# One fused block on one core: a key step moved by a slot, routing steps reordered, and waits gathered at the start of the expert stage

## The chip, the core and the metric

The kernel runs on one core of a Trainium2 chip. Its metric is the device time of one execution in microseconds (us); lower is better. The core has a matrix engine (TensorE, PE in the profile, with its weight loads as PEld), VectorE (DVE), ScalarE (ACT), GpSimd (POOL) and SyncE (SP), which here only issues transfers. Each engine works through its own list of instructions in order; between engines there are semaphores: an instruction waits until a counter has reached a value.

## What is computed

The reference is a transformer block with modulation: layer norm, latent attention with 8 heads, a residual, a second layer norm, and a mixture of 8 experts of which each token takes the best one, up to a capacity of 768 tokens per expert. There are 4 batches of 1024 tokens with 256 features.

```python
mod = (_silu(L0_c) @ L0_wmod).reshape(4, 6, 1, -1)
h = _layernorm(x) * (1 + ca) + sa
c_q = h @ W_DQ + b_DQ;  c_kv = h @ W_DKV + b_DKV
q = concat(heads(c_q @ W_UQ + b_UQ), heads(c_q @ W_QR + b_QR))
k = concat(heads(c_kv @ W_UK + b_UK), h @ W_KR + b_KR)
attn = softmax(q @ k.T / sqrt(160))
x = x + ga * ((attn @ v) @ W_O + b_O)
h = _layernorm(x) * (1 + cb) + sb
probs = softmax(h @ router_w.T)           # chosen_e = argmax, chosen_p = max
pos = running count of the tokens of the same expert; kept = pos < 768
y = gelu(buf @ w1 + b1) @ w2 + b2         # per expert, on its kept tokens
x = x + gb * y[chosen_e, pos] * chosen_p * kept
```

## The kernel before

The program has four stages, one after the other: projections into latents (stage one), attention (two), output projection with the second layer norm and routing (three), and the experts (four). Numbers are kept as pairs of 16-bit values, a high part and a low part, and each product is made of two or three matmuls of such parts.

**Attention.** There are 32 heads (4 batches of 8), and for each one eight slots of 128 keys. All engines walk through the same sequence of (p, k), head p and slot k, written out by `slots()`, and in one slot they work for several heads at once. TensorE makes, for halves f = 0 and 1 of 512 queries, the scores of a tile four slots ahead (`scores`, L732) and the products whose row maxima are taken for head p + 2 (`maxima`, L744). In the slots of `KEY_SLOTS` it makes one half of the keys of head p + 3 (`keys`, L752 and L753), and at the end of each slot but the last the value product of tile k of head p (`values`, L773, or L763 in slot 3, where the probabilities are used whole). In slot 7 the value product stands between the two halves.

The two halves of a head's keys go one after the other into one bank, `side_ps`. ScalarE copies the high part out (L802, at the end of the same slot), and VectorE then takes the low part (`keys_low`, L869, at the end of the following slot). TensorE may write the second half when the low part of the first is done (L750). The maxima have three banks, so TensorE waits for the reduction of the third before it (L739); the scores have two banks, emptied by ScalarE's exponentials (L798). GpSimd subtracts the high from the full probability for seven of eight tiles (L839). ScalarE also scales the finished head's output, two tiles in each slot that `NORM_AT` names (L817), and moves sums out in slot 7 (L810).

**Routing stage.** It runs in rounds of one tile of 128 tokens each, in groups g of four (j = 0 to 3). TensorE turns the attention output, projects it (`project`, L1289), turns the normalised tile (`turn`, L1299, `TURN_LAG` rounds later) and makes its logits two rounds after that (L1312). VectorE adds the residual (L1130) and computes the statistics; when eight tiles of a batch are there it chooses experts (`choose`, L1160 on), counts positions, and builds one-hot patterns (`blocks`, `lanes`, L1229) from which TensorE makes the table of tokens by slot (`table`, L1333). `collect` adds the table up (L1236, L1240).

**Expert stage.** Rows of each expert's tokens are gathered by GpSimd's indirect transfers, turned by TensorE (`turn`, L1819) and split into high (ScalarE, L1580) and low (VectorE, L1710). The up-projection of expert e runs in eight groups (L1839), each followed by a GELU (L1594) and a copy (L1614) on ScalarE and a subtraction on VectorE (`low`, L1720); then the down-projection (L1869). Late in each of the first halves ScalarE and VectorE convert the next expert's weights (L1627, L1730). At the start VectorE works out the plan for extra tiles (`plan`); the biases of these tiles (`plan_offsets`) are made after expert 2's up-projection. SyncE writes the gates of batches 2 and 3 to memory as soon as the first rows are there (L1016), and GpSimd's first gather of them waits for that (L1539).

## Time and profile before

| what | value |
|---|---|
| time, median of 3 runs | 916.58 us (914.97 to 918.4) |
| the profiled execution's own time | 914.97 us |
| its span, first to last instruction | 912.8 us |
| TensorE matmuls busy | 830.2 us, 91% of the span |
| VectorE / ScalarE / GpSimd busy | 665.1 / 622.4 / 682.4 us |
| granted TensorE clock, mean | 0.948 of full speed |

A share of busy time is an average over four stages. Matmuls are pipelined, and the profile draws each with its whole latency: 0.38 us for one of 512 columns, though the next can follow 0.22 later. So a nearly full TensorE row may still hide short waits, and the distance between starts tells more than the duration. In a timeline a merged row of several instructions starts with the first of them.

### The profile page before, as it was taken

Reading aid. Unit: us, or ns where it says so; the run is one execution under the profiler, and the core shown is the slowest. Engines: PE = TensorE matmul, PEld = TensorE weight load, DVE = VectorE, ACT = ScalarE, POOL = GpSimd, SP = SyncE. Lnnn points to the kernel's source line nnn. Section 1 sums busy time; section 2 is a strip of 40 time slices with the busy share of each in tenths; the row PEclk is TensorE's granted clock in tenths of the full one; section 3 lists DMA queues with packets and bytes.
Section 4 is the critical chain, followed back from the end, with each engine's and each line's share of the span. In section 5 each row is a group of like instructions: output and inputs, shape, how many; then the busy total and the mean of one; then the engine's idle time right before and its main releaser. Section 6 shows DMA issues by size and latency. Waiting matters only on the chain. (4 is left out here: it accounts for less than half of the span.)

```text
span 912.8 us, 21103 instructions
## 1 busy us (share of the span) xinstructions
PE 830.2 (91%) x8168; PEld 579.5 (63%) x8168; DVE 665.1 (73%) x1286; ACT 622.4 (68%) x1348; POOL 682.4 (75%) x486
## 2 busy tenths in 40 slices
PE   4896999999999999999999989964998899999896
PEld 1452467666667666766766679751665566668785
DVE  3745998988898898898899536976667566753342
ACT  3652588888888888888888847655665665646463
POOL 6106999999999999999999729745876667763641
PEclk9997799999999999999999989955999989999898
DMA  9401000000000000000000026564977877589950
GB/s 279 160 1 36 1 2 2 2 2 2 2 3 2 2 3 2 2 3 2 2 2 3 2 93 219 197 232 135 349 272 271 294 272 278 209 313 410 387 185 1
DMA packets 52277, 105.68 MB, mean 116 GB/s; under 512 B 11855, under 2 KB 42790, under 8 KB 49392
## 3 DMA queue, kind: packets, MB, share of 16 engines
q1 hardware_dynamic: 40386, 62.00, 19.9%
q0 software_dynamic: 9520, 42.10, 12.3%
q8 instruction: 64, 1.05, 0.5%
q10 hardware_dynamic: 2272, 0.24, 0.2%
q14 instruction: 35, 0.29, 0.1%
HBM read 70.39 MB, written 39.34 MB: 120 GB/s over the span
## 5 line engine op out<-in xcount | busy, mean ns | idle before, releaser
L839 POOL TENSOR_TENSOR prob_lo<-prob 128x1024 f16<-128x1024 f32 x218 | 408.4, 1903 | 18.2 <-ACT prob L798 15.5
L857 DVE TENSOR_REDUCE part_max<-x_ps 128x1 f32<-128x512 f32 x512 | 324.6, 681 | 41.3 <-PE x_ps L744 36.1
L798 ACT ACTIVATE prob<-st_ps 128x512 f32<-128x512 f32 x512 | 294.6, 596 | 54.5 <-PE st_ps L732 48.0
L744 PE MATMUL x_ps<-KX,CQ 98*128 98x512 f16 x512 | 202.3, 399 | 6.5 <-DVE part_max L857 3.2
L732 PE MATMUL st_ps<-CQ,KX 99*128 99x512 f16 x512 | 196.0, 384 | 2.9 <-ACT prob L798 1.8
L773 PE MATMUL acc_ps<-VV,prob 128*128 128x65 f16 x1776 | 136.3, 193 | 0.0
L773 PE MATMUL acc_ps<-VV,prob_lo 128*128 128x65 f16 x1776 | 136.0, 193 | 0.0
L773 PEld LDWEIGHTS acc_ps<-VV,prob 128*128 128x128 bf16 x1776 | 123.1, 98 | 17.9 <-DVE both L881 5.2
L773 PEld LDWEIGHTS acc_ps<-VV,prob_lo 128*128 128x128 f16 x1776 | 115.3, 97 | 23.0
L744 PEld LDWEIGHTS x_ps<-KX,CQ 98*128 98x128 f16 x512 | 73.8, 144 | 53.0 <-DVE part_max L857 31.0
L1869 PE MATMUL y_ps<-split,act_h 128*128 128x256 f16 x512 | 88.4, 277 | 8.9 <-DVE yo L1745 4.5
L732 PEld LDWEIGHTS st_ps<-CQ,KX 99*128 99x128 f16 x512 | 53.4, 105 | 45.9 <-ACT prob L798 35.3
L817 ACT ACTIVATE o_n<-both,rsum 128x32 f32<-128x32 f32 x256 | 81.2, 321 | 0.7 <-DVE rsum L882 0.7
L1594 ACT ACTIVATE act_f<-g_ps,cols 128x512 f32<-128x512 f32 x64 | 43.9, 686 | 53.1 <-PE g_ps L1839 49.7
L1869 PE MATMUL y_ps<-split,act_l 128*128 128x256 f16 x256 | 71.0, 277 | 1.0 <-issue 0.8
L1720 DVE TENSOR_TENSOR act_l<-act_f,act_h 128x512 f16<-128x512 f32 x64 | 42.9, 690 | 37.8 <-ACT act_h L1614 26.6
L1839 PE MATMUL g_ps<-xh,split 128*128 128x512 f16 x256 | 68.6, 386 | 1.5 <-DVE xl L1710 1.5
L763 PEld LDWEIGHTS acc_ps<-V,prob 128*128 128x128 f32 x544 | 66.1, 192 | 3.1
L763 PE MATMUL acc_ps<-V,prob 128*128 128x33 f32 x544 | 63.6, 272 | 0.0
L1869 PEld LDWEIGHTS y_ps<-split,act_h 128*128 128x128 f16 x512 | 49.5, 99 | 19.5 <-DVE yo L1745 5.0
L1486 POOL DMA_INDIRECT out<-yo,slot_token x32 | 36.9, 1154 | 32.4 <-DVE yo L1764 21.5
L802 ACT ACTIVATE KX<-side_ps 98x512 f16<-98x512 f32 x64 | 38.2, 597 | 29.9 <-PE side_ps L753 29.8
(268 smaller groups left out, 1460.4 us busy)
## 6 DMA issues: line engine op xcount, KB each, us to landing
whole_weights<-in_L_ffn_w SPq DMA_DIRECT2D x16, 1024.0 KB
weight_rows<-split SPq DMA_DIRECT2D x8, 2048.0 KB
x<-in_L_attn_h_t SPq DMA_DIRECT2D x8, 512.0 KB, 8.9
out<-x SPq DMA_DIRECT2D x4, 1024.0 KB, 5.6
tbuf<-x SPq DMA_DIRECT2D x4, 1024.0 KB, 8.0
token_rows<-hs SPq DMA_DIRECT2D x4, 1024.0 KB, 4.6
tbuf<-spare SPq DMA_DIRECT2D x4, 1024.0 KB, 4.6
mod<-kept_gates SPq DMA_DIRECT2D x1, 2048.0 KB, 7.0
```

Source lines behind the costliest of these rows:

```text
L732: mm(st_ps[i % 2][:], KX[:, n % KRING, k * P:(k + 1) * P], CQ[:, n % 2, b * S + f * HALF:b * S + (f + 1) * HALF], start=True, stop=True).t ...
L744: mm(x_ps[i % 3][:], queries_of[:, n % 2, b * P:(b + 1) * P, j], KX[0:QROWS, n % KRING, f * HALF:(f + 1) * HALF], start=True, stop=True).t ...
L763: last = mm(acc_ps[:, q, DC:VC], prob[:, k, q * P:(q + 1) * P], V32[:, b * ST + k, :], start=False, stop=False)
L773: last = mm(acc_ps[:, q, 0:VC], part[:, k, q * P:(q + 1) * P], VV[:, b * ST + k, 0:VC], start=k == 0 and q % 4 == 0 and i == 0, stop=k == ...
L798: nc.scalar.activation(prob[:, k, f * HALF:(f + 1) * HALF], st_ps[i % 2][:], ACT.Exp).then_inc(exp_done, 1)
L817: nc.scalar.activation(o_n[:, b * ST + t, h * DC:(h + 1) * DC], both[:, t, :], ACT.Copy, scale=rsum[:, t:t + 1]).then_inc(norm_done, 1)
L839: nc.gpsimd.tensor_tensor(prob_lo[:, k, :], prob[:, k, :], prob_top[:, k, :], ALU.subtract).then_inc(sub_pool, 1)
L857: nc.vector.tensor_reduce(part_max[:, n % 2, j, f:f + 1], x_ps[((n * ST + j) * 2 + f) % 3][:], AX.X, ALU.max).then_inc(smax_done, 1)
L1594: nc.scalar.activation(act_f[:, i % 3, 0:WIDTH], g_ps4[i % RINGS][:, 0:WIDTH], ACT.Gelu, bias=b1T[:, e, f:f + 1]).then_inc(gelu_done, 1)
L1720: V.tensor_tensor(act_l[:, f, :], act_f[:, i % 3, 0:WIDTH], act_h[:, f, :], ALU.subtract).then_inc(act_low, 1)
L1839: last = mm(g_ps4[i % RINGS][:, 0:WIDTH], w[:, k, f * P:(f + 1) * P], x[:, e % 2, k, :], start=c == 0 and k == 0, stop=c == 2 and k == KD - 1)
L1869: last = mm(y_ps[i % 2][:, 0:D], x[:, f, s * P:(s + 1) * P], w[:, f, :], start=c == 0 and f == 0, stop=c == 2 and f == FT - 1)
```

## The change

It is made of these edits. In attention `KEY_SLOTS` goes from (1, 4) to (1, 3), so that the second half of the keys, ScalarE's copy of it and VectorE's low part each come one slot earlier; the two scalings that ScalarE made in slot 3 go to slot 4. In the routing stage `TURN_LAG` is 7 instead of 8; `collect` runs at j = 0 instead of 1, and `table` at the end of the round with j = 0 instead of before the logits of the round with j = 1; the logits have one more wait. In the expert stage ScalarE and VectorE wait for the gates' transfers before the first expert, the offsets are computed in the plan, and the first transposition waits for all four gathers at once.

```diff
-        KEY_SLOTS = (1, 4)
+        KEY_SLOTS = (1, 3)
...
-                NORM_AT = {2: (0, 1), 3: (2, 3), 5: (4, 5), 6: (6, 7)}
+                NORM_AT = {2: (0, 1), 4: (2, 3), 5: (4, 5), 6: (6, 7)}
...
-        SCALE_LAG, TURN_LAG, WEIGHT_LAG = 6, 8, 22
+        SCALE_LAG, TURN_LAG, WEIGHT_LAG = 6, 7, 22
...
+                        if j == 0 and b:
+                            collect(b - 1)
                         if j == 1:
-                            if b:
-                                collect(b - 1)
                             choose(b)
...
                     if t == 0 and b >= 2:
+                        te.wait_ge(route, (b - 1) * NROUTE)
                         te.wait_ge(collected, b - 1)
...
-                    if j == 1 and routed_at(g):
-                        table(routed_at(g) - 1)
                     if 0 <= n - TURN_LAG - 2 < NT:
                         route_logits(n - TURN_LAG - 2)
                     if 0 <= n - TURN_LAG < NT:
                         turn(n - TURN_LAG)
                     if j == 3 and routed_at(g) is not None:
                         positions(routed_at(g))
+                    if j == 0 and routed_at(g):
+                        table(routed_at(g) - 1)
...
                 for k in range(KD):
                     rows_high(0, k)
+                for n in range(2):
+                    ac.wait_ge(gates_out[n], 16 * B // 2)
                 for e in range(E):
                     gelu(e, 0)
...
                     V.tensor_reduce(expert_hot[:], of, AX.X, ALU.add).then_inc(planned, 1)
-
-                def plan_offsets():
                     v.wait_ge(planned, 17)
...
                 down_weights_low(0)
+                for n in range(2):
+                    v.wait_ge(gates_out[n], 16 * B // 2)
                 for e in range(E):
...
                     if e == 2:
-                        plan_offsets()
                         split_base()
...
+                    if k == 0:
+                        for s in range(FIRST):
+                            te.wait_ge(xb_in[s], 16 * (e + 1))
                     if i >= 2:
                         te.wait_ge(xl_done, i - 1)
                     for s in range(FIRST):
-                        if k == 0:
-                            te.wait_ge(xb_in[s], 16 * (e + 1))
```

VectorE in one attention head, before: the maxima's reductions (L857), the low part of the keys (L869) and the sum of the head's output (L881).

```order
L857 TENSOR_REDUCE part_max<-x_ps 128x1 [waits max_done,smax_ready]
L857 TENSOR_REDUCE part_max<-x_ps 128x1 [waits smax_ready] x5
L869 TENSOR_TENSOR KX<-side_ps,KX 33x512 [waits kh_done]
L857 TENSOR_REDUCE part_max<-x_ps 128x1 [waits smax_ready] x6
L869 TENSOR_TENSOR KX<-side_ps,KX 33x512 [waits kh_done]
L857 TENSOR_REDUCE part_max<-x_ps 128x1 [waits smax_ready] x3
L881 TENSOR_TENSOR both<-acc_ps,raw 128x256 [waits norm_done,raw_done,pv_done]
```

The same piece of VectorE after the change:

```order
L857 TENSOR_REDUCE part_max<-x_ps 128x1 [waits max_done,smax_ready]
L857 TENSOR_REDUCE part_max<-x_ps 128x1 [waits smax_ready] x5
L869 TENSOR_TENSOR KX<-side_ps,KX 33x512 [waits kh_done]
L857 TENSOR_REDUCE part_max<-x_ps 128x1 [waits smax_ready] x4
L869 TENSOR_TENSOR KX<-side_ps,KX 33x512 [waits kh_done]
L857 TENSOR_REDUCE part_max<-x_ps 128x1 [waits smax_ready] x5
L881 TENSOR_TENSOR both<-acc_ps,raw 128x256 [waits norm_done,raw_done,pv_done]
```

Between the two low parts stand four reductions instead of six; the first low part keeps its place, after slot 2.

TensorE in the routing stage, before, around the first table (L1333), with the projection (L1289), logits (L1312) and the two kinds of transposition (L1281 of the attention output, L1299 of the normalised tile):

```order
L1281 MATMUL oT_ps<-ident,o_n 128x128 [waits staged]
L1281 MATMUL oT_ps<-ident,o_n 128x128
L1289 MATMUL a_ps<-projb,stage 128x256 [waits x1_done,staged]
L1289 MATMUL a_ps<-projb,stage 128x256
L1333 MATMUL lp_ps<-token_hot,lane_hot 128x48 [waits route]
L1333 MATMUL lp_ps<-token_hot,lane_hot 128x48 x15
L1312 MATMUL lp_ps<-router_b,hsT 128x8 [waits turned_out]
```

The same place after the change, from the end of the round before, where the lines are one or two further down:

```order
L1299 MATMUL tr_ps<-ident,hn 128x128 [waits turned_out,normal3]
L1299 MATMUL tr_ps<-ident,hn 128x128
L1334 MATMUL lp_ps<-token_hot,lane_hot 128x48 [waits route]
L1334 MATMUL lp_ps<-token_hot,lane_hot 128x48 x15
L1281 MATMUL oT_ps<-ident,o_n 128x128 [waits staged]
L1281 MATMUL oT_ps<-ident,o_n 128x128
L1289 MATMUL a_ps<-projb,stage 128x256 [waits x1_done,staged]
L1289 MATMUL a_ps<-projb,stage 128x256
```

The table now stands ahead of a transposition and a projection that it followed before.

ScalarE at the start of the expert stage, before: the first rows' high parts (L1580), the table load and the first GELUs (L1594).

```order
L1580 ACTIVATE xh<-xt_ps 128x512 [waits xt_ready] x2
L1594 ACT_TABLE_LOAD
L1594 ACTIVATE act_f<-g_ps,cols 128x512 [waits up_ready] x2
L1614 ACTIVATE act_h<-act_f 128x512 [waits gelu_done]
L1594 ACTIVATE act_f<-g_ps,cols 128x512 [waits up_ready]
```

And after:

```order
L1581 ACTIVATE xh<-xt_ps 128x512 [waits xt_ready] x2
L1595 ACT_TABLE_LOAD [waits up_ready,gates_out1]
L1595 ACTIVATE act_f<-g_ps,cols 128x512 [waits gates_out0]
L1595 ACTIVATE act_f<-g_ps,cols 128x512 [waits up_ready]
L1615 ACTIVATE act_h<-act_f 128x512 [waits gelu_done]
```

The table load had no wait and now carries two, that for the first up-projection among them; the first GELU waits for the other gate transfer.

## Rows read from the trace of the kernel before

**Rows 1.** The page: TensorE's granted clock in forty equal slices, in tenths.

```profile
PEclk9997799999999999999999989955999989999898
```

**Rows 2.** Timeline of TensorE in one head: start, duration, engine, line, operation, tiles.

```profile
310.66 0.44 PE L744 MATMUL x_ps<-KX,CQ 98*128 98x512 f16 x1
...
312.06 0.38 PE L744 MATMUL x_ps<-KX,CQ 98*128 98x512 f16 x1
...
313.86 0.38 PE L744 MATMUL x_ps<-KX,CQ 98*128 98x512 f16 x1
314.08 1.87 PE L763 MATMUL acc_ps<-V,prob 128*128 128x33 f32 x16
```

**Rows 3.** Timeline of VectorE in the same head; in brackets idle time and releaser.

```profile
313.80 0.69 DVE L869 TENSOR_TENSOR KX<-side_ps,KX 33x512 f16<-33x512 f32 x1
...
316.42 1.29 DVE L857 TENSOR_REDUCE part_max<-x_ps 128x1 f32<-128x512 f32 x2 [0.61 <-PE x_ps L744]
318.21 1.29 DVE L857 TENSOR_REDUCE part_max<-x_ps 128x1 f32<-128x512 f32 x2 [0.51 <-PE x_ps L744]
319.53 0.69 DVE L869 TENSOR_TENSOR KX<-side_ps,KX 33x512 f16<-33x512 f32 x1
...
323.39 1.28 DVE L857 TENSOR_REDUCE part_max<-x_ps 128x1 f32<-128x512 f32 x2
```

**Rows 4.** Timeline of GpSimd: seven subtractions of one head, the next head's first.

```profile
309.94 13.18 POOL L839 TENSOR_TENSOR prob_lo<-prob 128x1024 f16<-128x1024 f32 x7 [0.30 <-ACT prob L798]
323.43 1.90 POOL L839 TENSOR_TENSOR prob_lo<-prob 128x1024 f16<-128x1024 f32 x1 [0.31 <-ACT prob L798]
```

**Rows 5.** Timeline of the routing stage around the first table, TensorE, then VectorE.

```profile
576.69 0.51 PE L1312 MATMUL lp_ps<-router_b,hsT 128*128 128x8 f32 x4
...
577.30 0.38 PE L1281 MATMUL oT_ps<-ident,o_n 128*128 128x128 f32 x2
578.50 1.10 PE L1289 MATMUL a_ps<-projb,stage 128*128 128x256 f32 x4 [0.82 <-DVE x L1130]
580.00 0.57 PE L1333 MATMUL lp_ps<-token_hot,lane_hot 128*128 128x48 f16 x16 [0.40 <-DVE lane_hot L1229]
...
580.81 0.41 DVE L1130 TENSOR_TENSOR x<-a_ps,x 128x256 f32<-128x256 f32 x1
```

**Rows 6.** Timeline of VectorE: the last batch's choice of experts.

```profile
612.97 0.23 DVE L1160 TENSOR_REDUCE top<-lp_ps 128x8 f32<-128x64 f32 x1 [0.62 <-PE lp_ps L1312]
```

**Rows 7.** Timeline of ScalarE at the start of the expert stage.

```profile
631.53 0.60 ACT L1580 ACTIVATE xh<-xt_ps 128x512 f16<-128x512 f32 x1 [0.26 <-PE xt_ps L1819]
632.15 1.28 ACT L1594 ACT_TABLE_LOAD   x1
635.78 0.69 ACT L1594 ACTIVATE act_f<-g_ps,cols 128x512 f32<-128x512 f32 x1 [2.35 <-PE g_ps L1839]
637.43 0.69 ACT L1594 ACTIVATE act_f<-g_ps,cols 128x512 f32<-128x512 f32 x1 [0.96 <-PE g_ps L1839]
...
642.42 1.90 ACT L1627 ACTIVATE split<-whole_weights 128x2048 f16<-128x2048 f32 x1
...
645.31 0.68 ACT L1594 ACTIVATE act_f<-g_ps,cols 128x512 f32<-128x512 f32 x1
...
646.40 0.69 ACT L1594 ACTIVATE act_f<-g_ps,cols 128x512 f32<-128x512 f32 x1
```

**Rows 8.** Timelines of the expert stage: GpSimd, TensorE, VectorE.

```profile
639.81 1.00 POOL L1478 DMA_INDIRECT tb<-tbuf,slot_token  x1 [1.19 <-DMA tbuf<-spare]
650.20 0.39 PE L1869 MATMUL y_ps<-split,act_h 128*128 128x256 f16 x2
694.75 1.55 DVE L1703 TENSOR_TENSOR b_terms<-cols,expert_hot 128x768 f32<-128x768 f32 x1
696.33 0.95 DVE L1706 TENSOR_REDUCE b_extra<-b_terms 128x96 f32<-128x768 f32 x1
...
728.99 0.42 DVE L1745 TENSOR_TENSOR yo<-y_ps,b2w 128x256 f32<-128x256 f32 x1 [5.72 <-remote]
```

## The prediction

> **What bounds the kernel now.** I read first the page's forty slices, which separate four stages and show where TensorE's clock is granted in full. From about 110 to 530 us, the attention stage, it is at 1.0, as it is through most of the expert stage; it is at 0.5 around 600 to 620 us, where routing tables are made [rows 1]. Then I read the timeline of each engine through one steady head (eight slots), around 310 us.
>
> A head takes 13.48 us: the seven subtractions of GpSimd start at 309.94 and, with an idle 0.31, again at 323.43 [rows 4]. GpSimd needs 13.18 of them, so it isn't the bound, but a floor lies close under the present time. TensorE runs nearly back to back. Two places are held up: maxima of slot 1 wait for the reduction three before them (the reductions that start at 323.39 correspond to TensorE's 310.66 one head earlier) [rows 2, 3], and a score matmul of slot 0 waits for an exponential. Together I put that at some 0.5 us a head; the sum doesn't use this figure, only rival 2 does. VectorE is dense from 318.21 until far into the next head and rests only around slots 3 to 5 (0.61 and 0.51 idle) [rows 3]. So every step of this stage must be judged by when VectorE's results reach TensorE.
>
> **Keys in slot 3.** TensorE issues the second half of a head's keys after the maxima of slot 3 instead of slot 4, ahead of the value product. The second half goes into the same bank as the first, so it waits until VectorE has taken the low part of the first half, which stays in slot 2. In the trace the last maxima of slot 3 start at 313.86 and the value product at 314.08, so that is when TensorE reaches the new place [rows 2]. VectorE runs that low part from 313.80 to 314.49 [rows 3]. From VectorE's end to TensorE's next start pass some 0.1 us (the slot-0 reduction ends at 323.39 + 0.64 = 324.03, the maxima that wait for it run at 310.66 + 13.48 = 324.14). So the wait is 314.49 + 0.1 - 314.08 = **0.51 us**. Nothing hides it: value product, scores and maxima are all queued behind it on the same engine. It can't vanish through a faster VectorE either, because the two maxima of slot 2 only leave TensorE from 312.06 on and two reductions of 0.64 and the low part of 0.69 follow.
>
> What does the step give back? VectorE's low part of the second half moves from after slot 5 (319.53) to after slot 4. It lands in the idle time before 318.21, but TensorE hands slot 4's maxima over later by the two key matmuls, 2 x 0.22 = 0.44. Chain before: from the reductions of slot 5 at 318.21 to the one at 323.39 and its 0.64, dense, end 324.03. Chain after: slot 4's reductions at 316.42 + 0.44 + 0.51 = 317.37, then the same dense work, which is 324.03 - 318.21 = 5.82, plus slot 4's own two reductions, 1.31, so the end is at 324.50, 0.47 later than before (the moved low part is already among the 5.82). TensorE's maxima of slot 1 wait for just that. So the old wait in slot 1 persists almost whole, the new wait is added, and a head takes 13.95 us. ScalarE's copy moves into its idle time ahead of slot 4 and its two scalings move one slot back; its exponentials come no later against TensorE's new pace, so the wait of slot 0 shrinks rather than grows, and what it gives is lost to VectorE in slot 1.
>
> The steady pattern holds for heads 0 to 28 (no keys are made beside the last three): 29 x 0.47 = **+13.6 us**. Bounds: 0.38 a head if the slot-1 wait yields a little (+11), 0.51 if nothing does (+15). In the three rounds before head 0 VectorE is the bound anyway and I take nothing.
>
> **Routing stage.** The transposition of the normalised tile and its logits run one round earlier. Per tile that is 577.30 - 576.69 = 0.61 us of TensorE [rows 5]. While TensorE is the bound, in the first part of the stage, one more tile of it stands ahead of the residual, so the later part, where VectorE is the bound, starts 0.6 later. The table of batch 0 is now made ahead of the projection that before ran at 578.50, and it waits for VectorE's lane pattern, which let it start at 580.00. The projection then runs at about 580.8 to 581.9 and its residual, before at 580.81, follows at 581.9: with the collect taken out of the following round some 0.7 later [rows 5]. At the end the choice for the last batch no longer waits for its logits behind the table: 0.62 idle before 612.97 and the short steps around it, -0.7 [rows 6]. Sum **+0.6**; bounds -1 (the first two covered) to +2 (the table of batch 1 costs as well). The added wait on routing in the logits is met long before.
>
> **Start of the expert stage.** Three edits meet here. The merged waits of the first transposition can cost only the three transpositions that now stand behind the last gather; VectorE's plan, which gets longer, covers them. The moved offsets are two VectorE operations of 1.55 and 0.95 us [rows 8] directly ahead of the low halves that release the first up-projection: +2.45 on TensorE's start. The new wait of ScalarE for the gates is longer: GpSimd's first gather, which waits for the same two transfers, starts at 639.81 with the transfer named as its releaser [rows 8], while the first GELU now starts at 635.78 [rows 7]. And the built order shows something the diff doesn't: the table load for GELU, at 632.15 and 1.28 us long under cover [rows 7], now carries these waits. So the load starts at about 639.7, the first GELU at 641.0 and the second at 641.7 against 637.43, +4.2. ScalarE then is the bound: its pitch for one GELU and one copy is 1.09 where it runs dense (645.31 to 646.40), against TensorE's six matmuls of 0.22, 1.3, here, so that three of them give back 0.6 before the weight conversion at 642.42 [rows 7]. Everything behind that, up to the point from which TensorE runs dense, 650.20 [rows 8], moves by **+3.6 us**. VectorE's own wait for the gates ends before its first low half could start. Bounds: 2.5 (the offsets alone) and 4.2 (nothing caught up). Later on the offsets are gone from ahead of expert 2's first output. That takes 2.45 us off VectorE there, but the outputs behind it wait for returned transfers, as the one at 728.99 does [rows 8], so nothing is credited.
>
> A row and a rule differ on the table load. Here it starts at 632.15, 0.02 after the copy ahead of it ended, and takes 1.28 [rows 7]. The Trainium skill (ScalarE: Activation LUTs, section "What ACT_TABLE_LOAD costs") adds a drain of about 1.38 us to the same 1.28 for each switch; by it the stage's term would be +5.0 instead of +3.6. ScalarE is empty while it waits for the gates, so I go by the row.
>
> **Sum.** 13.6 + 0.6 + 3.6 = +17.8 us on the profiled execution's 914.97 (span 912.8 and 2.2 around it), which gives 932.8. That execution is the fastest of three and 1.6 below their median of 916.58; adding half of this I forecast **933.6 us**.
>
> **Rivals.**
> 1. The start of the expert stage is absorbed: VectorE waits up to 5.7 us for returned transfers in the middle of the stage (before 728.99) [rows 8], and were these transfers set by the DMA queues rather than by TensorE's pace, 3.6 us would vanish there. Against it: each of these scatters is issued only after VectorE's sum of its tile, which moves too. Time 930.0. Chance 0.13.
> 2. The key wait takes the place of the two waits in slots 0 and 1 (0.5 together) rather than adding to them: head 13.48 as before. For it: both are waits of the same engine for work that would go on meanwhile. Against: VectorE is dense from slot 4 on, and its chain above ends 0.47 later. Time 914.97 + 4.2 + 0.8 = 920.0. Chance 0.07.
> 3. Faster: the low part of the first half reaches TensorE before 314.08, and with VectorE's work spread more evenly TensorE's waits go as well, so that the head falls to GpSimd's floor of some 13.0 (7 subtractions back to back, 13.18 less the gap of 0.15 among them). It decides at a low part that ends 0.51 us earlier than now. 29 x 0.48 = -13.9, with the other terms +4.2: 906. Chance 0.03.
> 4. More waits: the drain of the table load, or one that grows with the shifted queues (exponentials behind the key copy, 0.2 a head): +6 on the forecast, 940. Chance 0.10.
> 5. The steps do what they say for the order of every engine, so "no effect" is only that the edits cancel; it is in rival 2.
>
> **How the numbers follow.** The main case has 0.67. Its own range is 11 to 15 for the heads, -1 to +2, 2.5 to 4.2: 928 to 937. Rival 1 lies at its lower edge. To hold 8 in 10 I reach from 926 to 939. A change of under 0.5% (4.6 us) can't be told from none by this kernel's runs (914.97 to 918.4). Faster is rival 3 alone, 0.03. Rival 2 at 920 lies on the border; I count 0.04 of it as the same. Slower takes the rest, 0.93.
>
> **What would show it.** In the changed profile: a head of 13.95 us by GpSimd's starts, with GpSimd's idle time before the fourth score tile larger; an idle TensorE of 0.5 us before the first key matmul after slot 3's maxima, released by VectorE's low part; VectorE idle over 1 us before slot 4. The table load of GELU around 640 us, released by a transfer, with the first GELU right behind. The residual after the first table later than its neighbours, and no idle before the last choice. Wrong would be the forecast if a head stays at 13.5 or less, whatever the other stages do: they weigh only 4 us.

## The result, and the profile after

| | before | changed kernel | difference |
|---|---|---|---|
| median of 4 runs | 916.34 us | 940.63 us | +24.3 us |
| lowest to highest | 914.97 to 918.4 | 939.48 to 941.23 | |
| profiled execution, span | 912.8 us | 935.6 us | +22.8 us |

The ratio is 1.0271, with a 95% interval of 1.0242 to 1.0302. The kernel is slower, as forecast, but by 24.3 us where the forecast had 17; the range (926 to 939) ends 1.6 us below the measured median. All 20 executions of the changed kernel on record lie between 936.8 and 946.3 us, with a median of 941.2.

The page of the changed kernel keeps the pattern of [rows 1]; the dip of TensorE's clock reaches one slice further:

```profile
PEclk9997799999999999999999989965899999999898
```

GpSimd's timeline gives the head, as [rows 4] did (start, duration, engine, line, operation, tiles; in brackets idle time and releaser):

```profile
301.28 13.01 POOL L839 TENSOR_TENSOR prob_lo<-prob 128x1024 f16<-128x1024 f32 x7 [1.08 <-ACT prob L798]
315.37 13.00 POOL L839 TENSOR_TENSOR prob_lo<-prob 128x1024 f16<-128x1024 f32 x7 [1.08 <-ACT prob L798]
```

The head is 315.37 - 301.28 = 14.09 us, where it was 13.48 and 13.95 was forecast. GpSimd needs 13.0 of it and waits 1.08. TensorE in the head that answers to [rows 2]:

```profile
321.61 0.44 PE L744 MATMUL x_ps<-KX,CQ 98*128 98x512 f16 x1
...
324.81 0.38 PE L744 MATMUL x_ps<-KX,CQ 98*128 98x512 f16 x1
325.50 0.42 PE L752 MATMUL side_ps<-KA,GH 128*98 128x512 f16 x1 [0.31 <-DVE KX L869]
325.76 0.38 PE L753 MATMUL side_ps<-KA,GL 128*98 128x512 f16 x1
325.97 1.87 PE L763 MATMUL acc_ps<-V,prob 128*128 128x33 f32 x16
...
331.11 0.44 PE L744 MATMUL x_ps<-KX,CQ 98*128 98x512 f16 x1
...
332.57 0.41 PE L744 MATMUL x_ps<-KX,CQ 98*128 98x512 f16 x1
...
335.70 0.44 PE L744 MATMUL x_ps<-KX,CQ 98*128 98x512 f16 x1
```

And VectorE, which answers to [rows 3]:

```profile
318.93 0.69 DVE L857 TENSOR_REDUCE part_max<-x_ps 128x1 f32<-128x512 f32 x1 [0.18 <-PE x_ps L744]
...
324.75 0.69 DVE L869 TENSOR_TENSOR KX<-side_ps,KX 33x512 f16<-33x512 f32 x1
325.48 1.29 DVE L857 TENSOR_REDUCE part_max<-x_ps 128x1 f32<-128x512 f32 x2
328.31 1.29 DVE L857 TENSOR_REDUCE part_max<-x_ps 128x1 f32<-128x512 f32 x2 [1.55 <-PE x_ps L744]
329.63 0.69 DVE L869 TENSOR_TENSOR KX<-side_ps,KX 33x512 f16<-33x512 f32 x1
330.36 2.49 DVE L857 TENSOR_REDUCE part_max<-x_ps 128x1 f32<-128x512 f32 x4
333.02 0.69 DVE L857 TENSOR_REDUCE part_max<-x_ps 128x1 f32<-128x512 f32 x1 [0.17 <-PE x_ps L744]
```

The key matmul could have started one pitch of 0.22 after the maxima of 324.81, at 325.03, and starts at 325.50: the new wait is 0.47, released by VectorE's low part (forecast: 0.51). VectorE's idle time ahead of slot 4 has grown to 1.55 (forecast: over 1 us). New is the last row: VectorE also waits 0.17 for the first maxima of slot 7, which TensorE issues at 332.57.

The two engines now form a loop. VectorE runs dense from that reduction (318.93) to the end of the low part (325.44), 6.51 us; TensorE starts 0.06 later and runs nearly dense from the keys (325.50) to the maxima of slot 7 and their reduction (333.02), 7.52 us. 6.51 + 0.06 + 7.52 is 14.09, the head.

Read at marks from the start of the two spans, the difference falls into these parts. The marks are the first maxima of head 2 (106.15, now 108.06), the last sum of halves (532.44, now 551.93), the copy of the counts that ends routing (620.33, now 641.05), the sixth GELU (644.22, now 667.70) and the last scatter (905.61, now 928.47).

| part | forecast | trace |
|---|---|---|
| up to the first maxima of head 2 | 0 | +1.9 |
| heads | 29 x 0.47 = 13.6 | +17.6, or 29 x 0.61 |
| routing | +0.6 | +1.2 |
| start of the expert stage | +3.6 | +2.8 |
| rest of the expert stage | 0 | -0.6 |
| sum | +17.8 | +22.9 |

The remaining 1.4 us to the medians are spread: the profiled executions lie 1.4 (before) and 3.1 us (after, 937.48) below the medians.

### The profile page after: what moved, and what is told of

The parts are those of the page before. It is cut to its first block and busy times, and to the rows that moved or that the text cites. A ratio compares the mean times of both kernels' runs of the same rounds, so it can differ in the third digit from the quotient of the medians.

```text
span 935.6 us, 21114 instructions
## 1 busy us (share of the span) xinstructions
PE 836.5 (89%) x8168; PEld 574.0 (61%) x8168; DVE 665.6 (71%) x1286; ACT 618.4 (66%) x1348; POOL 681.4 (73%) x486
## 5 line engine op out<-in xcount | busy, mean ns | idle before, releaser
L857 DVE TENSOR_REDUCE part_max<-x_ps 128x1 f32<-128x512 f32 x512 | 325.2, 682 | 60.3 <-PE x_ps L744 55.2
```

Source lines behind the costliest of these rows:

```text
L857: nc.vector.tensor_reduce(part_max[:, n % 2, j, f:f + 1], x_ps[((n * ST + j) * 2 + f) % 3][:], AX.X, ALU.max).then_inc(smax_done, 1)
```

## The experiments

All kernels are the one before or the changed one with the edit shown. The kernel before ran beside each batch, with medians of 918.1, 919.1, 920.5 and 918.8 us and single runs from 911.7 to 925.8. Where a kernel ran once, that can't settle 3 us, and it is read by its stages. Three yardsticks: **the head** is the distance from the first maxima of head 2 to those of head 30, divided by 28 (13.50 before, 14.10 after); **routing** goes from the last sum of halves to the copy of the counts (87.9 before; 86.7 to 88.3 in the twelve experiments that leave its code alone); **expert start** goes from there to the sixth GELU (23.9 before; 23.7 to 25.1 in the eleven experiments that leave its code alone). So a difference of under 1.5 us in one of these two needs the rows behind it.

### The keys by themselves, and the rest by itself

```diff
-        KEY_SLOTS = (1, 4)
+        KEY_SLOTS = (1, 3)
...
-                NORM_AT = {2: (0, 1), 3: (2, 3), 5: (4, 5), 6: (6, 7)}
+                NORM_AT = {2: (0, 1), 4: (2, 3), 5: (4, 5), 6: (6, 7)}
```

> The kernel before with KEY_SLOTS = (1, 3) and the two scalings of slot 3 in slot 4, nothing else. Theory: this part carries nearly all of the loss. In the two traces attention ends 19.5 us later (532.44 to 551.93): 1.9 us before head 0's values (the maxima of head 2 start at 106.15 and 108.06) and then 0.61 us a head, 13.48 to 14.09. So I expect maxima of head 2 at about 108.1, a head of 14.09 us and the end of attention at 551.9; the time is 19 to 20 us above the kernel before, about 936. Rival: the three other parts and this one act on each other (the clock, the queues), and alone it costs the 13.6 us of the forecast: head 13.95, time about 930.

Measured: 935.43 us against 918.1, ratio 1.0201 (1.0155 to 1.0248), so +18.5 us (14 to 23). Head 14.10, maxima of head 2 at 107.65, last sum of halves at 551.45. The attention loss of the changed kernel is there without its other parts.

The rest is the changed kernel with these two lines as before.

> The changed kernel with KEY_SLOTS and NORM_AT as before: routing, offsets and the waits for the gates remain. Theory: +1.2 us by the end of routing (the last choice 20.72 later in the trace after, 19.5 of it from attention) and +2.75 at the start of the expert stage, of which the middle of that stage gives back or takes up to 1 us: 919.5 to 921 against 916.3. Rival: the returned transfers in the middle of the expert stage absorb it all: 916 to 917.

Measured: 922.9 us, ratio 1.0046 (1.0029 to 1.0063), so +4.2 us (2.7 to 5.8). The head is the 13.50 of before. Routing takes 91.6 us, +3.7 and more than the 1.2 in the changed kernel; the expert start takes 26.6, +2.7, as there. Routing and start together are 6.4 in this trace, the measured time has 4.2 of them, with 5.8 as its upper end. So most of it arrives; whether the rest was absorbed later, or routing was cheaper in the runs without a trace, isn't shown. The two halves of the change sum to 18.5 + 4.2 = 22.7 us by their ratios, and 24.3 was measured for both, inside the intervals.

### What makes the head 14.1 and not 13.95

First, TensorE's maxima of slot 7 ahead of the value product:

```diff
                         if is_head(ns):
                             scores(ns, ks, f)
-                        if f == 0 and k == ST - 1 and is_head(p):
-                            values(p, k)
                         if is_head(p + 2):
                             maxima(p + 2, k, f)
+                        if f == 0 and k == ST - 1 and is_head(p):
+                            values(p, k)
```

> As e1_keys_alone, and TensorE issues the first maxima of slot 7 ahead of the value product there instead of behind it. Theory: my forecast of 13.95 us a head took VectorE as dense from slot 4 on, while TensorE, itself later, brings the first maxima of slot 7 too late (VectorE idle 0.17 at 333.02 in the trace after). With the maxima first, this idle time goes and a head is the 13.95 us of the forecast: 4 us below e1_keys_alone. Rival: the extra 0.14 us a head comes from ScalarE, whose exponentials stand behind the key copy and four pairs of scalings; then the head stays at 14.09 and the time equals that of e1_keys_alone.

Measured: 929.11 us, ratio 1.0112 (1.0090 to 1.0134). The head is 13.87. VectorE's rows in this kernel:

```profile
325.49 1.29 DVE L857 TENSOR_REDUCE part_max<-x_ps 128x1 f32<-128x512 f32 x2 [1.55 <-PE x_ps L744]
326.81 0.69 DVE L869 TENSOR_TENSOR KX<-side_ps,KX 33x512 f16<-33x512 f32 x1
327.54 3.08 DVE L857 TENSOR_REDUCE part_max<-x_ps 128x1 f32<-128x512 f32 x5
330.65 0.43 DVE L881 TENSOR_TENSOR both<-acc_ps,raw 128x256 f32<-128x256 f32 x1
```

The idle 0.17 ahead of slot 7 is gone and five reductions run in one piece, so TensorE's arrival at slot 7 was on the path. The head falls by 0.23, more than the 0.14 that were missing, and lies 0.08 below my 13.95. The 0.08 fits the length that I gave to VectorE's dense stretch: from slot 4's reductions (325.49) to the end of the reduction behind which the maxima of slot 1 wait it is 7.01 here, where the forecast added up 324.50 - 317.37 = 7.13. The swap was not tried on the kernel before.

Then the key slots alone, with the scalings of ScalarE where they were (only the first of the two edits above):

> The kernel before with KEY_SLOTS = (1, 3) only; ScalarE's scalings stay in slots 2, 3, 5 and 6. Theory: ScalarE is idle over 1 us ahead of slot 4 and bears no part in the head's time; a head is 14.10 as in e1_keys_alone. Rival: ScalarE's order matters, and the head differs by 0.1 us or more from 14.10.

Measured: head 14.11, time 932.20 in one run. The place of ScalarE's scalings has no part in it.

Then, from e1_keys_alone again, the new wait itself is taken away, by VectorE's order in slot 2:

```diff
                     if is_head(p + 2):
                         maxima(p + 2, k, 0)
+                    if k == 2 and is_head(p + 3):
+                        keys_low(p + 3, 0)
...
-                    if k - 1 in KEY_SLOTS and is_head(p + 3):
-                        keys_low(p + 3, KEY_SLOTS.index(k - 1))
+                    if k == 4 and is_head(p + 3):
+                        keys_low(p + 3, 1)
```

> As e1_keys_alone, and VectorE takes the low part of the first half between the two reductions of slot 2 instead of behind both, 0.64 us earlier. Theory: the key wait in slot 3 (0.47) vanishes, and the head falls by about that, from 14.10 to 13.6: still 0.1 above the kernel before, since TensorE has the two key matmuls ahead of the maxima of slot 7. Attention ends at about 538 to 540. Rival (my third one before the result): with the low part early the head falls below 13.48. Second rival: VectorE is the bound whatever the order, and the head stays at 14.1.

Measured: head 13.59, last sum of halves at 537.29 (time 923.38, one run). The wait of 0.47 was worth 0.51 a head. It also answers my third rival: the low part ended 0.60 earlier against the last maxima of slot 3 (317.38 against 317.35, where it was 314.49 against 313.86 before), past the point from which that rival should have decided, and the head did not fall below 13.48.

Both orders together:

> The change's key slots with both reorderings: VectorE's low part of the first half between the reductions of slot 2, and TensorE's first maxima of slot 7 ahead of the value product. Theory: the key wait goes (0.47 a head) and so does VectorE's idle time ahead of slot 7 (0.14 to 0.23), a head is 13.4 to 13.45 us, as in the kernel before or a little less; only the 1.9 us before head 0 are left: attention ends at 533 to 534.5, time 0 to 2 us above the kernel before. Rival: TensorE's earlier maxima only push the value product of slot 7 and with it the sum of halves; the head stays at the 13.6 of e5_low_early.

Measured: 917.58 us against 920.46, ratio 0.9976 (0.9941 to 1.0011), no difference that can be told. The head is 13.35, 0.05 below what I expected. With two reorderings a kernel with the change's key slots is as fast as the one before. What the same two would give to the kernel before was not tried.

### What is lost before head 0

ScalarE in the changed kernel, ahead of head 0, and TensorE beside it:

```profile
100.56 0.60 ACT L802 ACTIVATE KX<-side_ps 98x512 f16<-98x512 f32 x1 [3.03 <-PE side_ps L753]
101.17 1.28 ACT L798 ACT_TABLE_LOAD   x1
102.47 1.09 ACT L798 ACTIVATE prob<-st_ps 128x512 f32<-128x512 f32 x2
```

```profile
99.43 0.66 PE L752 MATMUL side_ps<-KA,GH 128*98 128x512 f16 x1 [0.68 <-DVE KX L869]
...
103.12 0.61 PE L732 MATMUL st_ps<-CQ,KX 99*128 99x512 f16 x1 [0.89 <-ACT prob L798]
```

In the kernel before, the first exponential stood ahead of the key copy of slot 4, and its table was loaded in the idle time before it:

```profile
97.51 1.28 ACT L798 ACT_TABLE_LOAD   x1
99.18 0.60 ACT L798 ACTIVATE prob<-st_ps 128x512 f32<-128x512 f32 x1 [0.39 <-PE st_ps L732]
```

Now the copy of slot 3 comes first, and the load sits behind its wait and holds up the scores. Here is one early exponential, added to e1_keys_alone:

```diff
+                nc.scalar.activation(raw[:, 0, 0:1], ident[:, 0:1], ACT.Exp)
                 NORM_AT = {2: (0, 1), 4: (2, 3), 5: (4, 5), 6: (6, 7)}
```

> As e1_keys_alone, with one exponential of a single column of constants as ScalarE's first instruction of the stage, so that the load of the table for the exponential no longer follows the key copy of slot 3 (101.17 in the trace after) but runs in idle time ahead of the first key copy. Theory: of the 1.9 us lost before head 0's values some 0.9 are TensorE's second score matmul waiting for the first exponential behind that load (103.12, idle 0.89), the rest is the wait for the keys (0.68 at 99.43) and the lower clock. The maxima of head 2 come 0.9 to 1.3 us earlier than in e1_keys_alone, at 106.8 to 107.2, heads stay at 14.09. Rival: the load is hidden by the waits of VectorE, and all 1.9 us are the key wait: nothing changes.

Measured: maxima of head 2 at 106.43, 1.2 earlier than in e1_keys_alone although the stage's first maxima came 0.57 later; from the one to the other it is 24.07 us, against 25.87 there and 24.02 before. Heads 14.11. TensorE's wait of 0.89 for the exponential is gone, the key wait of 0.67 is still there. But the load isn't all of the 1.8: TensorE's clock also returned to 2.4 GHz over 3 us earlier (windows of e1_keys_alone, then of e4_exp_early; the last number but two is the granted clock, 0.50 in the changed kernel and 0.90 in the one before).

```profile
103.00:107.00 4.00, 4.00 (x11) 1.36 (x10) 3.01 (x5) 2.76 (x6) 3.77 (x3) 0.55 0.02 4
```

```profile
103.00:107.00 4.00, 3.96 (x14) 1.44 (x12) 3.94 (x8) 3.81 (x7) 4.00 (x4) 0.95 0.00 0
```

By the distances between TensorE's starts (pitch 0.43 at this clock) the wait for the keys cost 1.32 - 0.43 = 0.89 us in e1_keys_alone and the one behind the load 1.52 - 0.43 = 1.09, together about what was lost. e4_exp_early has the first and not the second. So of the 1.8 it got back, 1.1 is the load, and the other 0.7, which covers most of the key wait, came with the earlier clock. Whether the missing load also set the clock isn't separated. One us doesn't show in the time (936.14 and 935.43).

### Where the keys do best

```diff
-        KEY_SLOTS = (1, 4)
+        KEY_SLOTS = (1, 5)
...
-                NORM_AT = {2: (0, 1), 3: (2, 3), 5: (4, 5), 6: (6, 7)}
+                NORM_AT = {2: (0, 1), 3: (2, 3), 4: (4, 5), 6: (6, 7)}
```

> The kernel before with KEY_SLOTS = (1, 5) and the scalings of slot 5 in slot 4: the second half of the keys one slot later than before, where the change put it one slot earlier. Theory: a head is a loop of two paths, TensorE from the maxima that waited in slot 1 to those of the slot from which VectorE runs dense (slot 5 before), then VectorE to the first reduction of slot 0. The key matmuls (2 x 0.22) leave TensorE's path, VectorE's own work stays as long, so the head shortens from 13.48 by up to 0.44, to 13.1, where GpSimd's seven subtractions (13.0) and TensorE's own work are the floor: attention 8 to 11 us shorter, time 0.8 to 1.2% below the kernel before. Rival: VectorE's low part, now in slot 6, ends its dense stretch later or the two engines are at their floors already: head 13.45 to 13.5, no difference in time.

Measured: 921.47 us against 919.07, ratio 1.0035 (1.0006 to 1.0063); the head is 13.66, 0.16 longer. The theory missed. VectorE there:

```profile
319.19 2.65 DVE L857 TENSOR_REDUCE part_max<-x_ps 128x1 f32<-128x512 f32 x4 [0.60 <-PE x_ps L744]
322.34 1.29 DVE L857 TENSOR_REDUCE part_max<-x_ps 128x1 f32<-128x512 f32 x2 [0.50 <-PE x_ps L744]
```

I had taken the slot from which VectorE runs dense as given (slot 5). It moves with the keys: the dense stretch now begins at slot 6, at 322.34, and the keys are again on TensorE's path ahead of it. That tells why nothing was gained; why 0.16 was lost was not traced.

Next, the first key matmuls are put into a wait that TensorE has anyway:

```diff
+                        if f == 1 and k == 1 and is_head(p + 3):
+                            keys(p + 3, 0)
                         if is_head(p + 2):
                             maxima(p + 2, k, f)
-                    if k in KEY_SLOTS and is_head(p + 3):
-                        keys(p + 3, KEY_SLOTS.index(k))
+                    if k == KEY_SLOTS[1] and is_head(p + 3):
+                        keys(p + 3, 1)
```

> The kernel before (keys in slots 1 and 4), with the two key matmuls of slot 1 ahead of the second maxima of that slot instead of behind them. Those maxima wait some 0.25 us for VectorE's first reduction of slot 0 (310.66, after a score matmul at 310.21). Theory: this wait is on the loop that sets the head; the keys (0.44) fill it, the maxima leave TensorE 0.2 later, and everything behind is 0.27 us earlier, so the head falls from 13.48 to 13.2, close to GpSimd's 13.0 to 13.18: attention 6 to 8 us shorter, time 0.6 to 0.9% below the kernel before. Rival: the wait simply reappears at the next maxima, which now leave later (VectorE's reductions keep their order), and the head stays at 13.48.

Measured: **906.18 us** against 920.46, ratio 0.9868 (0.9818 to 0.9917): the fastest kernel here, ahead of both. TensorE in slot 1, and GpSimd over a head:

```profile
304.77 0.38 PE L732 MATMUL st_ps<-CQ,KX 99*128 99x512 f16 x1
304.99 0.38 PE L752 MATMUL side_ps<-KA,GH 128*98 128x512 f16 x1
305.20 0.38 PE L753 MATMUL side_ps<-KA,GL 128*98 128x512 f16 x1
305.42 0.38 PE L744 MATMUL x_ps<-KX,CQ 98*128 98x512 f16 x1
```

```profile
304.50 13.01 POOL L841 TENSOR_TENSOR prob_lo<-prob 128x1024 f16<-128x1024 f32 x7 [0.17 <-ACT prob L800]
317.69 7.45 POOL L841 TENSOR_TENSOR prob_lo<-prob 128x1024 f16<-128x1024 f32 x4 [0.18 <-ACT prob L800]
```

Score, keys and maxima follow at 0.22 with no wait, and the head is 317.69 - 304.50 = 13.19, of which GpSimd needs 13.01.

Last, all four orders on the change's slots: the keys in the wait, the early low part, the maxima of slot 7 first and the early exponential.

> The change's key slots (1, 3) and scalings, with four orders set against its waits: the first keys ahead of the waiting maxima of slot 1, VectorE's low part between the reductions of slot 2, the first maxima of slot 7 ahead of the value product, and one early exponential of constants. Theory: TensorE's own work is about 13.0 us a head and GpSimd's seven subtractions 13.01; all other waits are gone, so a head is 13.1 (13.0 to 13.2), 0.1 below e12_keys_in_wait (13.21) or equal to it, and the 1.9 us ahead of head 0 shrink to under 1. Attention ends at 519 to 523, time about 905, the same as e12_keys_in_wait within the spread. Rival: moving the low part and the keys at once brings a new wait (the low part now waits for ScalarE's key copy) and the head is above 13.3.

Measured: 913.07 us against 918.76, ratio 0.9946 (0.9920 to 0.9973); the head is 13.34, not 13.1. That step missed too. Against the 13.21 of e12_keys_in_wait 0.13 is missing, in two places. The first is slot 0 (TensorE, then ScalarE):

```profile
318.66 0.38 PE L744 MATMUL x_ps<-KX,CQ 98*128 98x512 f16 x1
319.13 0.39 PE L732 MATMUL st_ps<-CQ,KX 99*128 99x512 f16 x1
```

```profile
318.20 0.39 ACT L812 ACTIVATE raw<-acc_ps 128x264 f32<-128x264 f32 x1
318.48 1.67 ACT L800 ACTIVATE prob<-st_ps 128x512 f32<-128x512 f32 x3
```

The score could start at 318.88 and starts at 319.13. This wait of 0.25 was 0.19 in e12_keys_in_wait, so it brings 0.06. The maxima ahead of the value product make that product end later, so ScalarE's copy of its result comes later, and the exponential behind it, for which the score waits, too. The second place is slot 6:

```profile
316.04 0.39 PE L732 MATMUL st_ps<-CQ,KX 99*128 99x512 f16 x1
316.32 0.44 PE L744 MATMUL x_ps<-KX,CQ 98*128 98x512 f16 x1
```

Score to maxima is 0.27 instead of 0.22, and the value product follows after another 0.27 instead of 0.22, as in the changed kernel (331.11); e12_keys_in_wait has neither. These two places bring 0.06 + 0.11, less 0.03 that is saved in slot 7. The same four orders without the swap in slot 7 were not tried, so that the swap costs here what it gave in e3_maxima_first is my reading and not shown.

### Routing

TensorE ahead of the first table, in the changed kernel, against 0.82 and 0.40 of idle time in [rows 5]:

```profile
600.48 0.57 PE L1334 MATMUL lp_ps<-token_hot,lane_hot 128*128 128x48 f16 x16 [2.54 <-DVE lane_hot L1229]
```

The table by itself, with its collection on VectorE at the start of the same round and the wait on `route` that goes with it:

```diff
-                    if j == 1 and routed_at(g):
-                        table(routed_at(g) - 1)
...
+                    if j == 0 and routed_at(g):
+                        table(routed_at(g) - 1)
```

> The kernel before with the table and its collection one round earlier (TURN_LAG stays 8, nothing else). In the run with all of the change but the keys (e2_rest_alone) the routing stage took 3.8 us more, in the changed kernel 1.2; in both TensorE stands idle for 2.54 us before the first table, where it was 0.82 and 0.40 before, but only in e2_rest_alone is its granted clock at half from 582 to 588. Theory: the table's place makes that idle time, alone: idle about 2.3 us before the first table, and counts at +0.7 us if the clock stays in full, +3 to +4 if it falls. Rival: the idle time needs TURN_LAG 7, and alone the table costs nothing (counts within 0.3 us of before).

Measured: the idle time is 2.53, routing takes 91.0 us, +3.1. The earlier lag by itself:

```diff
-        SCALE_LAG, TURN_LAG, WEIGHT_LAG = 6, 8, 22
+        SCALE_LAG, TURN_LAG, WEIGHT_LAG = 6, 7, 22
```

> The kernel before with TURN_LAG = 7 alone. Theory: TensorE has one more tile's transposition and logits (0.61 us) ahead of the residuals while it is the bound, then VectorE is the bound again; counts come 0.3 to 0.6 us later than in the kernel before relative to the first residual, TensorE's idle before the first table stays at 0.8 and 0.4, and its clock stays in full until 595. Rival: the last choice no longer waits for its logits, and the stage is 0.3 to 0.7 us shorter.

Measured: routing takes 93.4 us, **+5.5**, ten times my expectation. TensorE, then VectorE:

```profile
581.47 1.09 PE L1309 MATMUL lp_ps<-cols,shift_cols 128*128 128x64 f32 x4 [2.07 <-DVE table_f L1236]
```

```profile
586.01 0.42 DVE L1130 TENSOR_TENSOR x<-a_ps,x 128x256 f32<-128x256 f32 x1 [3.12 <-PE a_ps L1289]
```

One round earlier, the next batch's first logits reach TensorE before VectorE has collected the table that occupies their bank. TensorE waits 2.07, and VectorE then 3.12 for the projection behind it. Not all of the 5.5 is this wait, as TensorE's clock fell here too. Of the traces in which it fell, lag alone costs 5.5, lag and table together 3.7: the earlier table gives back 1.8, by one trace of each. Lag alone at the full clock was not seen.

The same code, lag and table together, costs 3.7 in e2_rest_alone and 1.2 in the changed kernel. The clock tells them apart (the windows of the eight us behind the table: busy time of PE, PEld, DVE, ACT and POOL, then the granted clock, 1.00 being 2.4 GHz and 0.50 being 1.2 GHz; changed kernel, then e2_rest_alone, e10_table_alone and e11_lag_alone):

```profile
600.00:608.00 8.00, 7.43 (x71) 6.80 (x72) 5.86 (x23) 3.94 (x13) 5.94 (x9) 1.00 0.77 257
```

```profile
580.00:588.00 8.00, 7.45 (x45) 6.80 (x46) 4.71 (x18) 2.46 (x7) 5.18 (x7) 0.59 0.77 258
```

```profile
582.00:590.00 8.00, 7.89 (x50) 7.22 (x51) 5.14 (x19) 2.95 (x9) 4.96 (x7) 0.65 0.72 243
```

```profile
580.00:588.00 8.00, 6.53 (x29) 6.10 (x30) 4.15 (x15) 3.48 (x10) 4.65 (x7) 0.57 0.56 191
```

In the first two TensorE idles for 2.54 us ahead of the table and has the same busy time behind it, but does 71 matmuls in the one and 45 in the other. The Trainium skill (TensorE: Matmul & The Clock Gate, Part 1, The HAM clock gate) says of the rise of the clock at a kernel's start that it comes earlier or later from run to run of one kernel; these two windows, of two kernels with the same code here, show the like for the fall.

### The start of the expert stage

ScalarE in the changed kernel, which answers to [rows 7]:

```profile
652.97 0.60 ACT L1581 ACTIVATE xh<-xt_ps 128x512 f16<-128x512 f32 x1 [0.26 <-PE xt_ps L1822]
659.51 1.28 ACT L1595 ACT_TABLE_LOAD   x1 [5.94 <-DMA tbuf<-spare]
660.80 1.26 ACT L1595 ACTIVATE act_f<-g_ps,cols 128x512 f32<-128x512 f32 x2
```

The load waits for a gate transfer, with the GELU right behind, as forecast. The waits by themselves (this on ScalarE, the same on VectorE ahead of its first low half):

```diff
+                for n in range(2):
+                    ac.wait_ge(gates_out[n], 16 * B // 2)
```

> The kernel before with only the new waits of ScalarE and VectorE for the gates. Theory: the gates land at about 638.8 in the time of the kernel before (659.51 less 20.72), the table load for GELU starts there, the first GELU at 640.1, the second at 640.8 against 637.43; ScalarE then runs dense at 1.09 a tile, so that the sixth GELU (644.22 before) comes 2.4 to 2.8 us later: the wait alone costs what waits and offsets cost together (2.75). Rival: the waits are covered and only the offsets cost: the sixth GELU within 0.5 us of before.

Measured: the load at 638.84, the first GELU at 640.13, expert start 26.6 us, +2.7. The offsets by themselves, as part of the plan instead of a function called in expert 2:

```diff
-                def plan_offsets():
-                    v.wait_ge(planned, 17)
+                    v.wait_ge(planned, 17)
...
-                        plan_offsets()
```

> The kernel before with only the offsets moved into the plan. Theory: 2.45 us of VectorE stand ahead of the low halves, TensorE starts 2.5 later, and since it is the slower engine here (1.3 a tile) nothing is caught up: the sixth GELU (644.22 before) comes 2.3 to 2.5 us later. With e7_gates_alone at 2.65 and both together at 2.75, the two overlap instead of adding. Rival: the offsets are hidden behind ScalarE's first high parts, the sixth GELU within 0.5 us of before.

Measured: expert start 26.7 us, +2.8; the first low half comes 2.5 later. Each edit alone costs what both cost, 2.8: they lie on two engines beside each other, and the longer counts. The waits, with the table loaded ahead of them (`warm` is a new tile of one column):

```diff
+                nc.scalar.activation(warm[:], ident[:, 0:1], ACT.Gelu)
                 for n in range(2):
                     ac.wait_ge(gates_out[n], 16 * B // 2)
```

> As e7_gates_alone, with one GELU of a column of constants ahead of the waits for the gates, so that the table is loaded at about 632 in ScalarE's idle time. Theory: in e7_gates_alone 1.28 of the 2.65 us at the sixth GELU are the load standing behind the waits (638.84 to 640.12); here the first GELU starts at 638.9 and the sixth is 1.3 to 1.4 us later than in the kernel before. Rival: what counts is the time at which the gates land and TensorE's pace, and the sixth GELU is as late as in e7_gates_alone.

```profile
631.86 1.28 ACT L1640 ACT_TABLE_LOAD   x1
633.15 0.20 ACT L1640 ACTIVATE warm<-ident 128x1 f32<-128x1 f32 x1
638.73 1.26 ACT L1595 ACTIVATE act_f<-g_ps,cols 128x512 f32<-128x512 f32 x2 [5.38 <-DMA tbuf<-spare]
```

Measured: expert start 25.3 us, +1.4. Half of what the waits cost, 1.3 of 2.7, was the table load that they held back: the first GELU is 1.40 earlier than in e7_gates_alone, and so is the sixth.

The one-run times of these kernels don't order them: 923.9 for e10_table_alone and e7_gates_alone (the kernel before beside them 919.1), 921.4 for e8_offsets_alone and 924.4 for e9_gates_gelu_early (920.5), 920.0 for e11_lag_alone (918.8).

## Why the prediction was right or wrong

**The order of the terms and the mechanism of the largest were right.** The heads carry three quarters of the loss, through a wait of 0.47 us (0.51 forecast) for VectorE's low part, with VectorE idle 1.55 ahead of slot 4. Removing that wait alone gave back 0.51 a head.

**The step that failed in the heads** is "then the same dense work". I shifted VectorE's chain and held it dense to the end; I did not follow TensorE's. In the changed kernel VectorE isn't dense: it waits 0.17 for the maxima of slot 7, which TensorE brings too late. Before, they started here, and VectorE's reduction of them 0.47 later, about as soon as it could (0.45 where it waits for them):

```profile
321.00 0.42 PE L744 MATMUL x_ps<-KX,CQ 98*128 98x512 f16 x1
```

From the place of the keys in slot 3 to these maxima TensorE took 321.00 - 314.08 = 6.92, and now 332.57 - 325.50 = 7.07, with the same two key matmuls in it. So it comes 0.47 + 0.15 = 0.62 later, not 0.47. Of the 0.15, 0.04 lies right behind the new wait (325.50 to 325.76, instead of 0.22), and 0.11 in slot 6, where the maxima of 331.11 (0.27 behind the score ahead of them, as is the value product behind them) have to wait for the reduction three before them (from 330.36 to about 331.00). A head grew by 0.61 instead of 0.47, 4.0 us in all. TensorE's chain shifted by my 0.51 alone would hardly have shown it: the maxima ready at 321.00 + 0.51 + 0.45 = 321.96, VectorE free for them at 321.47 + 0.47 = 321.94. e3_maxima_first, which brings these maxima ahead of the value product, took that and 0.09 more away. My upper bound of 0.51 a head was too low: it allowed for the key wait and nothing behind it. That the wait of slot 0 would shrink was wrong as well; it is 0.19 in both kernels.

**"In the three rounds before head 0 VectorE is the bound anyway and I take nothing" was wrong**: +1.9 us. TensorE waits there, 0.68 us idle for VectorE's low part and 0.89 for the exponential, whose table load now follows the key copy of slot 3. I had found the same displacement for GELU in the built order and did not look for it at ScalarE's other function. With an early exponential the second wait and the whole loss were gone, though 0.7 of that came with a clock that rose sooner.

**Routing**: +0.6 forecast, +1.2 in this trace, inside the bounds of -1 to +2, but +3.7 with the same code in e2_rest_alone. That the sum came near is luck in part: I priced the lag as one more tile of work, and alone it brings a wait of 2.07 for the bank of the logits, which the earlier table, priced as a second loss, takes away again. The idle time of 2.5 us ahead of the table, and what the clock makes of it, I had not seen.

**Start of the expert stage**: +2.8 against 3.6, inside the bounds. I dated the gates by the gather that waits for them (639.81); ScalarE was released at 638.84, 0.97 earlier. Table load, GELU and catch-up followed as described.

The 1.38 us of drain on top of the load that the Trainium skill states (ScalarE: Activation LUTs, section "What ACT_TABLE_LOAD costs") don't show here: at 101.17 the load starts 0.01 after the copy ahead of it ends, the exponential 0.02 after the load.

**The rivals.** The second (a new wait in place of old ones) is out: TensorE's wait in slot 1 shrank only from 0.23 to 0.22. The third is out by e5_low_early. The first (absorption by returned transfers) isn't borne out for the 3.6: the expert stage after the sixth GELU gave back 0.6 here. But its scatter is larger than any such term, and of the 6.4 of e2_rest_alone 4.2 came through, so a part may be absorbed. In the eleven experiments that leave its code alone, the stage took from 284.4 to 292.2 us from the counts to the last scatter, 285.3 in the trace before. The fourth, "more waits", at 940 with a chance of 0.10, has the right size, by causes that it didn't name: the drain isn't seen, and the exponentials behind the key copy cost the heads nothing, as TensorE's wait of 0.19 for one in slot 0 is the same in both kernels. That its number fits is luck.

**The range** (926 to 939) missed for want of the 4.0 and the 1.9. With them the sum is 914.97 + 17.8 + 5.9 + 0.8 = 939.5.

## What to carry to other kernels

When a step is put on one engine's path, shift both engines of the loop, not just the one that waits last: write the head as "VectorE dense from here to here, then TensorE dense from here to there", and ask at each later meeting point who is late now. Leave room above the result: the 0.15 that decided here arose inside TensorE's stretch, and two shifted chains alone would have met at slot 7 almost level. The slot from which an engine runs dense is a result of the order and moves with it; and what paid most here was to put matmuls ahead of another that waits anyway. Where a wait or a copy is moved ahead of an engine's first use of a function, look in the built order for the table load behind it.

## What the runs showed of the hardware that was not expected

TensorE's clock around an idle time of 2.1 to 2.5 us: beside one of 2.54 us in e2_rest_alone it fell to 1.2 GHz about 1 us after TensorE had started again (window 580.00 to 581.50 at 1.00, 581.50 to 588.00 at 0.50), in e10_table_alone (2.53) and e11_lag_alone (2.07) while TensorE still stood idle (581.00 to 582.00 at 0.50; 580.00 to 581.40 at 0.51), and in the changed kernel, with 2.54, it did not fall. The same code cost 2.5 us more in e2_rest_alone than in the changed kernel.

The spread of the expert start goes with the same clock. In the kernel before and the eleven experiments that leave its code alone the first up-projection matmul comes 12.7 us behind the counts, and the full clock 15.5 to 18.5 us behind them. Where it comes first (15.5) the sixth GELU is at 23.7, where it comes last (18.5) at 25.1.

The expert stage from the counts to the last scatter, with unchanged code, varied by 8 us from kernel to kernel. In those six of all 17 traces where it took 290.5 us or more, TensorE was at 1.2 GHz for 17 to 21 us of it (counted from 25 us behind the counts), in the other eleven (284.4 to 289.4 us) for 7 to 14 us. VectorE's waits for returned transfers don't order them: 5.8 us in the longest stage (e9_gates_gelu_early, 295.1), 11.2 in the shortest (e15_keys_old_scalings, 284.4). Whether the clock makes the stage long, or the waits of a long one the clock fall, wasn't tried. Terms below 8 us can be read at marks within a trace, but not in the time of one run.
